# Shared-expert chunks in two alternating pairs of PSUM banks, begun one step sooner, with the inputs ahead of the outputs

**Profile.** How to read it: one execution, slowest core, us unless ns; L and a number is a source line. 1 busy time by engine, 2 the same in 40 slices (tenths; PEclk the granted TensorE clock), 3 DMA queues, 4 the chain that set the end, 5 groups by cost and what they waited for, 6 DMA issues and landing times.

```text
span 705.6 us, 24579 instructions
## 1 busy us (share of the span) xinstructions
PE 583.2 (83%) x8258; PEld 485.2 (69%) x8258; DVE 515.7 (73%) x2067; ACT 481.8 (68%) x1325; POOL 474.4 (67%) x622
## 2 busy tenths in 40 slices
PE   1899999999999783888888888766568999999393
PEld 0678888888888672666565656544558998889272
DVE  2898999889888622579999998654756776667273
ACT  3799999999899841577786777655236776666032
POOL 3667899999989963242677676454614777677573
PEclk9999999999999975899999999976899999999697
DMA  8420000001100001234455646322667566672393
GB/s 285 127 56 2 2 4 3 2 3 31 40 2 4 2 1 46 55 85 126 148 177 170 187 145 185 118 91 90 200 204 227 156 172 197 174 206 94 132 334 131
DMA packets 53641, 77.81 MB, mean 110 GB/s; under 512 B 8456, under 2 KB 42512, under 8 KB 52880
## 3 DMA queue, kind: packets, MB, share of 16 engines
q1 hardware_dynamic: 42768, 56.50, 27.2%
q0 software_dynamic: 7632, 16.87, 6.7%
q10 hardware_dynamic: 3120, 2.88, 1.2%
HBM read 48.62 MB, written 27.49 MB: 108 GB/s over the span
## 4 chain that ended last, share of the span: by engine, by line
PE 23%; DVE 18%; issue 9%; POOL 3%; ACT 3%; SPq 2%; DMA 1%; DVEq 0%; ACTq 0%; POOLq 0%
PE bank L2282 6%; DVE mnx L1541 4%; PE bank L2311 4%; PE bank L2300 2%; PE bank L2251 2%; DVE we_lo L1581 2%; PE bank L1766 2%; SPq L1314 1%; PE bank L1919 1%; POOL ya L2101 1%; PE bank L2292 1%; PE bank L1838 1%; DVE min_hl L1548 1%; PE bank L1815 1%; DVE min_hl L1550 1%
## 5 line engine op out<-in xcount | busy, mean ns | idle before, releaser
L2093 POOL DMA_INDIRECT y_rows<-front,ix x95 | 93.7, 987 | 52.2 <-DVE ix L2197 26.3
L566 ACT ACTIVATE sc<-sc,mn 128x128 f32<-128x128 f32 x256 | 82.6, 417 | 2.4 <-DVE mn L785 2.4
L1390 POOL DMA_INDIRECT x_rows<-rows,slot_ix x64 | 65.1, 1017 | 16.4 <-issue 13.2
L2118 ACT ACTIVATE gT<-bank 128x512 f16<-128x512 f16 x95 | 56.3, 594 | 26.8 <-DVE eh_lo L2201 21.9
L785 DVE CUSTOM_DVE_ANT_0 sc<-bank,rel 128x128 f32<-128x128 f32 x256 | 57.6, 286 | 0.8 <-issue 0.5
L794 DVE TENSOR_TENSOR pT_lo<-bank,pT_hi 128x512 f16<-128x512 f32 x64 | 43.2, 676 | 4.9 <-ACT pT_hi L573 4.8
L2193 DVE COPY front<-bank 128x256 f32<-128x256 f32 x63 | 26.8, 425 | 22.9 <-PE bank L2311 22.1
L969 PE MATMUL bank<-hT,w_hi 128*128 128x128 f16 x384 | 42.1, 223 | 1.2 <-POOL hT L376 0.9
L1541 DVE TENSOR_REDUCE mnx<-bank 128x4 f32<-128x512 f32 x64 | 39.6, 682 | 3.9 <-PE bank L1815 3.8
L573 ACT ACTIVATE pT_hi<-bank 128x512 f16<-128x512 f32 x64 | 38.5, 604 | 4.5 <-PE bank L928 4.2
L928 PE MATMUL bank<-ident,sc 128*128 128x128 f32 x256 | 39.4, 277 | 1.1 <-DVE k_lo L775 1.1
(11 more groups left out here) (318 smaller groups left out, 2340.8 us busy)
## 6 DMA issues: line engine op xcount, KB each, us to landing
east<-in_experts SPq DMA_DIRECT2D x32, 384.0 KB, 3.3
hT<-x_rows SPq DMA_DIRECT2D x95, 129.0 KB
rows<-xhl SPq DMA_DIRECT2D x16, 512.0 KB, 4.0
hT<-y_rows SPq DMA_DIRECT2D x16, 512.0 KB, 5.5
x_rows<-pad_block SPq DMA_DIRECT2D x32, 129.0 KB, 2.8
wst<-in_wcat SPq DMA_DIRECT2D x8, 256.0 KB, 7.5
front<-in_ctx_t SPq DMA_DIRECT2D x16, 128.0 KB, 2.7
out<-fin ACTq DMA_DIRECT2D x16, 128.0 KB, 4.8
```

Of the source, the lines that this page charges most:

```text
L566: done = act.activation(sc[:, g, j], sc[:, g, j], ACT.Exp, bias=mn[:, n % 2, g, j:j + 1], scale=-1.0)
L1390: pool.indirect_dma_start(shared.x_rows, bass.IndirectOffsetOnAxis(ap=slot_ix[:, n, k:k + 1], axis=0), rows4[:, q, k], None).then_inc(shar ...
L2093: pool.indirect_dma_start(c.y_rows, bass.IndirectOffsetOnAxis(ap=ix[:, n % IX], axis=0), yo[:, n % YO], None, bounds_check=NDEST - 1, oob_ ...
L2118: act.activation(gT[:, n % U], GT_BANK[n % len(GT_BANK)], ACT.Copy).then_inc(gt_r, 1)
```

**Starting point.**

| what | value |
| --- | --- |
| median of 3 runs | 708.65 us (708.06 to 709.45) |
| profiled execution | 707.37 us, span 705.6 us |
| mean granted TensorE clock | 0.943 of full speed |
| TensorE matmul busy | 583.2 us (83%) |
| VectorE busy | 515.7 us (73%) |
| ScalarE busy | 481.8 us (68%) |
| GpSimd busy | 474.4 us (67%) |
| first input product of a shared chunk (L1919) | at 437.9 us |
| last input product of a shared chunk (L1919) | at 521.7 us |
| first gather of the expert stage on SyncE (L2077) | at 519.65 us |
| first transpose of the expert stage on TensorE (L2300) | at 525.7 us |

**Reference program.**

```python
x = layernorm(x + self_attention(x))
x = layernorm(x + cross_attention(query=x, key=ctx, value=ctx))      # 16 heads
# feed-forward:
topk_idx, topk_w = route(x)                                          # 4 of 32 experts
mixed  = sum over the chosen experts of topk_w * down(silu(gate(x)) * up(x))
sg = silu(einsum('bsh,ih->bsi', x, shared_gate_w))                   # shared expert, width 256
su = einsum('bsh,ih->bsi', x, shared_up_w)
shared = einsum('bsi,hi->bsh', sg * su, shared_down_w)
x = layernorm(x + mixed + shared)
```

**Patch.** Chunks use two pairs of banks in turn. Even chunks use GU0 and GU1 as before, odd chunks GU2 and GU3, which take a turn in the banks of the score groups 2 and 3. The semaphores stay one for each tile of a chunk, and the new `parity` lets a bank's turn skip the chunks that use the other pair. FIRST_SH goes from 17 to 16, so chunks 0, 1 and 2 (before: 0 and 1) have their inputs in steps that hold scores, and everything of the shared expert is issued one step sooner. On TensorE, the inputs of a chunk now come ahead of the output of the chunk before it in each step.

```diff
--- before.py
+++ after.py
@@ -31,7 +31,7 @@
 EW = 6 * EI
 PIECES = ((0, 1, 2), (3, 4))
 NCH = NB // 2
-FIRST_SH = 17
+FIRST_SH = 16
 PAD_GROUPS = 4
 LATE_PADS = {8: (16, 24), 15: (24, 32)}
 PAD_PARTS = 16
@@ -101,8 +101,8 @@
 
 
 class Turns:
-    def __init__(self, orders, lags, reads, emptied, counts={}, every={}):
-        self.orders, self.lags, self.reads, self.emptied, self.counts, self.every = orders, lags, reads, emptied, counts, every
+    def __init__(self, orders, lags, reads, emptied, counts={}, every={}, parity={}):
+        self.orders, self.lags, self.reads, self.emptied, self.counts, self.every, self.parity = orders, lags, reads, emptied, counts, every, parity
 
     def wait(self, pe, use, n):
         i = n + self.lags[use]
@@ -113,7 +113,7 @@
                 prev = order[k % len(order)]
                 tile = i + k // len(order) - self.lags[prev]
                 each = self.every.get(prev, 1)
-                if 0 <= tile < self.counts.get(prev, NB) and (tile + 1) % each == 0:
+                if 0 <= tile < self.counts.get(prev, NB) and (tile + 1) % each == 0 and tile % 2 == self.parity.get(prev, tile % 2):
                     pe.wait_ge(self.emptied[prev], self.reads.get(prev, 1) * (tile + 1) // each)
                     break
 
@@ -1207,12 +1207,13 @@
         o_bank, shared_banks = banks[4], banks[0:4] + banks[5:8]
         o_heads = o_bank[:].rearrange("p (h d) -> p h d", h=NH)
 
+        GU = ["GU0", "GU1", "GU2", "GU3"]
         LAGS = {"XT": 0, "XPQ": 2, "XPK": 2, "XPV": 3, "S0": 3, "S1": 3, "S2": 3, "S3": 3, "MT": 3, "T0": 3, "T1": 3, "T2": 3, "T3": 3,
-                "OT": 4, "XT2": 5, "XWO": 5, "TX": 6, "LG": 6, "CN": 7, "GU0": FIRST_SH, "GU1": FIRST_SH, "SD": FIRST_SH + 1}
+                "OT": 4, "XT2": 5, "XWO": 5, "TX": 6, "LG": 6, "CN": 7, **{u: FIRST_SH for u in GU}, "SD": FIRST_SH + 1}
         ORDERS = [["S0", "TX", "LG", "T0"],
                   ["S1", "XT2", "T1", "GU1"],
-                  ["S2", "XPV", "T2"],
-                  ["S3", "MT", "T3"],
+                  ["S2", "XPV", "T2", "GU2"],
+                  ["S3", "MT", "T3", "GU3"],
                   ["OT", "GU0"],
                   ["XPQ", "CN", "XWO"],
                   ["XPK", "XT", "SD"]]
@@ -1220,13 +1221,18 @@
         sc_bank, scT_bank = [room[f"S{g}"] for g in range(NG)], [room[f"T{g}"] for g in range(NG)]
         x2_ready = sem("x2_ready")
         assert all(room[u] is bank for u, bank in (("XPQ", banks[6]), ("XPK", banks[7]), ("XPV", banks[2])))
-        filled = {u: c.front_filled[u] if u in c.front_filled else sem(f"xps_{u}") for u in LAGS}
-        emptied = {u: x2_ready if u == "XWO" else c.front_emptied[u] if u in c.front_emptied else sem(f"xrd_{u}") for u in LAGS}
-        wait_turn = Turns(ORDERS, LAGS, {"XPK": 2, "GU0": 2, "GU1": 2}, emptied, {"GU0": NCH, "GU1": NCH, "SD": NCH}, {"CN": 2}).wait
+        filled = {u: c.front_filled[u] if u in c.front_filled else sem(f"xps_{u}") for u in LAGS if u not in GU[2:]}
+        emptied = {u: x2_ready if u == "XWO" else c.front_emptied[u] if u in c.front_emptied else sem(f"xrd_{u}") for u in LAGS if u not in GU[2:]}
+        emptied |= {"GU2": emptied["GU0"], "GU3": emptied["GU1"]}
+        wait_turn = Turns(ORDERS, LAGS, {"XPK": 2} | {u: 2 for u in GU}, emptied, {u: NCH for u in (*GU, "SD")}, {"CN": 2},
+                          {u: j // 2 for j, u in enumerate(GU)}).wait
         shhi_r, shlo_r = sem("shhi_r"), sem("shlo_r")
 
-        def gate_up(b, j):
-            return room[f"GU{b}"][:, j * D:(j + 1) * D].rearrange("p (k t) -> p k t", k=KT)
+        def half_of(n, b):
+            return GU[2 * (n % 2) + b]
+
+        def gate_up(n, b, j):
+            return room[half_of(n, b)][:, j * D:(j + 1) * D].rearrange("p (k t) -> p k t", k=KT)
 
         def flipped(u):
             return room[u][:].bitcast(F16)[:, 0:2 * D].rearrange("p (s k t) -> p s k t", s=2, k=KT)
@@ -1494,7 +1500,7 @@
                     if live(n, NCH):
                         act.wait_ge(filled[f"GU{b}"], n + 1)
                         wait(act, shlo_r, n)
-                        act.activation(shid[:, b], gate_up(b, 0), ACT.Silu).then_inc(emptied[f"GU{b}"], 1)
+                        act.activation(shid[:, b], gate_up(n, b, 0), ACT.Silu).then_inc(emptied[f"GU{b}"], 1)
 
                 def sh_high(n):
                     if live(n, NCH):
@@ -1698,7 +1704,7 @@
                 def sh_mult(n, b):
                     if live(n, NCH):
                         dve.wait_ge(emptied[f"GU{b}"], 2 * n + 1)
-                        dve.tensor_tensor(shid[:, b], gate_up(b, 1), shid[:, b], ALU.mult).then_inc(emptied[f"GU{b}"], 1)
+                        dve.tensor_tensor(shid[:, b], gate_up(n, b, 1), shid[:, b], ALU.mult).then_inc(emptied[f"GU{b}"], 1)
 
                 def sh_low(n):
                     if live(n, NCH):
@@ -1910,13 +1916,13 @@
 
                 def sh_in(n, b):
                     if live(n, NCH):
-                        wait_turn(pe, f"GU{b}", n)
+                        wait_turn(pe, half_of(n, b), n)
                         for j, col in enumerate((C_SG, C_SU)):
                             for m in range(KT):
                                 t = 0
                                 for x_, y_ in ((0, 0), (1, 0), (0, 1)):
                                     for k in range(KT):
-                                        done = pe.matmul(gate_up(b, j)[:, m], W[x_][:, k, col + m * P:col + (m + 1) * P], shared.xT[:, 2 * n + b, y_, k],
+                                        done = pe.matmul(gate_up(n, b, j)[:, m], W[x_][:, k, col + m * P:col + (m + 1) * P], shared.xT[:, 2 * n + b, y_, k],
                                                          start=t == 0, stop=t == 5)
                                         t += 1
                         done.then_inc(filled[f"GU{b}"], 1)
@@ -1947,9 +1953,9 @@
                     scores_T(i - 3, (2, 3))
                     out_proj(i - 5)
                     x1_T(i)
-                    sh_out(i - FIRST_SH - 1)
                     sh_in(i - FIRST_SH, 0)
                     sh_in(i - FIRST_SH, 1)
+                    sh_out(i - FIRST_SH - 1)
                 for u in ("CN", "LG", "GU0", "GU1"):
                     pe.wait_ge(emptied[u], {"CN": NB // 2, "LG": NB, "GU0": 2 * NCH, "GU1": 2 * NCH}[u])
                 pe.wait_ge(xpv_rd, NB)
```

**After the run.** The edit cost 0.96% of the run time.

| what | before | after |
| --- | --- | --- |
| median | 708.67 us (707.76 to 711.78, 12 runs) | 716.14 us (710.62 to 721.23, 12 runs) |
| profiled execution, span | 707.37 us, 705.6 us | 714.16 us, 712.4 us |
| mean granted TensorE clock, profiled | 0.943 | 0.934 |
| busy us of TensorE, VectorE, ScalarE, GpSimd | 583.2, 515.7, 481.8, 474.4 | 587.9, 516.4, 484.4, 475.7 |

The ratio of after to before is 1.0096, 95% interval 1.007 to 1.0122: the kernel became about 0.96% slower. No engine has new work: TensorE runs 8258 matmuls in both kernels, and its 4.7 us more of busy time go with the lower clock. The rest went into waits.

A forecast was written before the change was run, and what follows sets the result against it. The prediction took the last pair's routing, with scatters and SyncE's gathers behind it, to set the end. It summed 4.1 + 2.5 + 1.5 - 3 = +5.1 us to 713.6 us, range 707.5 to 718.0.

The forecast's parts named there:

- the prediction's sum of +5.1 us: Whole kernel: 4.1 for step 16, 2.5 for step 17, 1.5 for steps 18 to 20, less 3 for sooner gates.
- What sets the end: Last pair's routing, then scatters, then SyncE's gathers release TensorE; ending the shared chunks one step sooner gives nothing directly.
- One chunk beside one more step of scores, +4.1 us: Step 16 now carries a chunk beside scores; claimed to cost about 4.1 us, 15.0 instead of 10.92.
- The output in step 17, +2.5 us: Step 17 adds chunk 0's output (TensorE 1.47 us) and VectorE's add and low part (0.69 each): about +2.5 us.
- -3 us because ScalarE's gates start sooner: Steps 18 to 20: gates start one output (1.47 us) sooner, counted as 1 us per step.
- +1.5 us by an add that waits longer: Steps 18 to 20: output behind next inputs, VectorE's add still ahead of the products; +0.5 us per step.
- The prediction's way to a faster kernel, 704.7 us: Steps 16 and 17 cost 1 us each, steps 18 to 20 gain 2 each; faster by over 0.2%: chance 0.20.

**Why the prediction was right, and the term that missed.**

The main cause: the change puts the inputs of one more chunk of the shared expert, and the output of another, into steps 16 and 17, which the cross-attention's scores already fill. From one step's first score reduction to the next they grew by 3.99 and 2.17 us, both at full clock, and they lie ahead of the routing of the last pair of tiles, on which the expert stage waits for its rows. With the earlier start alone the kernel was slower too (ratio to before 1.0069, 1.0026 to 1.0112); with the new banks and order but the old start no loss is shown (1.0032, 0.9987 to 1.0078). The later steps gave nothing back, in part because of one badly placed VectorE add: moving it gave back 0.7%. In all the kernel went from 708.67 to 716.14 us, ratio 1.0096 (1.007 to 1.0122); 713.6 was forecast, and the prediction's sum of +5.1 us on 708.65 gives 713.75.

- **What sets the end: right.** The prediction said that the routing of the last pair and SyncE's gathers behind it set the end, and that the shared chunks only had to keep ahead. The first of the last 8 scatters moved from 505.63 to 513.37 us, by 7.7, and the span by 6.8. Before the change the last inputs of the shared expert ended just as SyncE's next gather was due (521.90 and 521.94 us); now they end sooner, and nothing came of it: the first 8 gathers take 3.66 us in both. From the gather that releases TensorE (540.44 us before, 547.07 after) to the end it took 165.16 and 165.33 us.
- **One chunk beside one more step of scores, +4.1 us: right.** Measured +3.99 (10.93 to 14.92 us). Every kernel that began at step 16 shows 14.89 to 14.92; the one with the new banks and order but the old start has 10.93 again. The mechanism is the chain inputs (2.87 us), then ScalarE, then VectorE, and only then the next scores. The choice of the pair can't matter in step 16, where chunk 0 has the old pair in every kernel. In all, two pairs instead of one, with the early start and the old order, changed nothing that shows (1.0077 against 1.0069).
- **The output in step 17, +2.5 us: right in size.** Measured +2.17 at full clock; a second execution took 18.19 us instead of 17.15, with a granted clock of 0.91, which is +3.2. The three durations that the prediction named for this term (1.47, 0.69 and 0.69 us) add up to 2.85, so the term was rounded down.
- **Steps 18 to 20, -3 us because ScalarE's gates start sooner, and +1.5 us by an add that waits longer: this missed.** A net -1.5 was forecast; from step 18's first reduction to GpSimd's subtraction for tile 15 it was +0.10 us in one execution and +2.3 in another. The add, which adds a chunk's output to its tiles, stands in VectorE's list ahead of the next chunk's gate-times-up products. It waits for the output, and the output now stands behind the inputs. Behind those products wait ScalarE's float16 copy of them (the high part) and the normalization that the routing needs. Between 420 and 535 us the add waited 12.6 us for TensorE instead of 7.0, and the copy 19.9 us for VectorE instead of 5.9; these are sums of all such waits, on the path or not. With the add moved behind the products the copy waited 9.3 and 8.9 us, these steps took 42.32 and 43.72 us instead of 47.50 and 49.73, and side by side the ratio fell from 1.0114 to 1.0044. Of these 5.2 and 6.0 us, 2.0 and 4.1 are TensorE's busy time for the same matmuls; an estimate for the add is what is left, 3.2 and 1.9 us against the 1.5 that were put down.
- **Whether the gates gave their 3 us isn't shown.** With the add moved, these steps are 3.7 to 5.1 us shorter than in the kernel before (47.40). But there the add waits 7.0 us too, and it wasn't moved there. And TensorE was busy 3.4 and 2.0 us less with the same 397 matmuls, at clocks of 0.88 and 0.84 against 0.78. An estimate from these numbers: about 1.7 us in both executions is left for earlier gates and moved add together.
- **Together.** With the add moved, the whole way from step 16 to the scatter is 88.81 and 89.54 us, against 88.64 before and 95.11 and 98.34 in the changed kernel. There steps 16 and 17 cost 5.2 and 4.6 us, the later steps give about as much back, and that kernel stands at 1.003 (0.9988 to 1.0073) and 1.0044 (1.0011 to 1.0076). The prediction's way to a faster kernel, 704.7 us, wanted the two steps to cost 1 us each; even that kernel doesn't reach it.
- **How much is the clock.** Among executions whose mean granted clock lay between 0.932 and 0.936, the kernel before took 708.79 to 711.66 us (7 executions, median 710.32), the changed kernel 713.13 to 717.73 (5, median 714.16), and the one with the add moved 708.46 to 712.9 (11, median 711.35). So about 3.8 us of the change's cost stand at an equal clock. The rest goes with a lower mean clock (0.931 against 0.942 over all executions compared); whether the new waits lowered it isn't told apart.
- **What stays open.** The new order without the earlier start has later steps of 52.18 us, longer than any other. Its clock in step 18 was 0.70 against 0.88 before; how much is the add and how much the clock isn't told apart. Two pairs alone, and the moved add with the old start, were not tried. And 1.27 us of the profiled difference arose ahead of step 16, in code that is the same in both.

TensorE can't slip the output past the inputs: on the Trainium skill's page "TensorE: Matmul & The Clock Gate", section "Step-by-step: what each phase is for", only weight loads are pulled ahead and matmuls keep their program order. The trace agrees: in step 17 the inputs run from 443.96 us for 2.68 us, and the output starts at 446.64.

**What to carry to other kernels.**

In a pipeline where each engine works a fixed list in order, moving an instruction on one engine moves every wait for it on the others: after a swap on TensorE, look on VectorE and ScalarE for what consumes the moved result, and for what stands behind that consumer. Work that seems to fit into idle time of TensorE can cost its full length, and the hand-over of its banks (2.87 us of matmuls cost 3.99 here), when the next step's first product waits for those banks. Before work is started sooner, look which wait ends last: here the stage behind was fed by the routing, and ending the shared expert earlier bought nothing.

**What the runs showed of the hardware.**

TensorE's granted clock accounts for a good part of the difference between single executions. The same code ran step 17 (from its first score reduction to the next step's) in 17.15 us at clock 1.00 and in 18.19 at 0.91, and with the start alone 236 matmuls took 16.17 us at 0.83 instead of 13.03. Half a clock is 1.2 GHz, full is 2.4. In step 17 of the changed kernel TensorE idles 2.0 us for the minima of the scores, and with the start alone the same idle time (2.00 us, until 437.13) was followed by a drop: a pair of 128x256 products took 0.38 us at 438.63 and 0.63 at 439.17. In the changed kernel's profiled execution none came. The times of the changed kernel spread with it: 710.62 to 721.23 us in 12 runs, with mean clocks of 0.939 and 0.925 at the two ends. The Trainium skill's page "TensorE: Matmul & The Clock Gate", section "What's actually happening", has the clock follow recent activity, with a switching point that varies from run to run; these rows agree.

Where the shared expert began a step sooner and had its inputs ahead of its outputs, TensorE had little work between the first of the last 8 scatters and the first gather: 54 matmuls, at clocks of 0.72, 0.87, 0.74 and 0.94 in four executions. The kernels with only one of the two had 102 or 120 matmuls there and clocks of 0.98 to 1.00. Stretches of the changed kernel (window in us, length, busy us and number of instructions of PE, PEld, DVE, ACT and POOL, granted clock, share and GB/s of the DMA engines):

```profile
515.00:520.00 5.00, 1.48 (x13) 1.11 (x12) 3.13 (x9) 0.66 (x2) 3.97 (x4) 0.93 0.83 235
520.00:525.00 5.00, 2.72 (x12) 1.66 (x12) 1.35 (x3) 0.63 (x1) 2.98 (x3) 0.50 0.88 297
525.00:530.00 5.00, 1.09 (x9) 0.77 (x10) 3.55 (x20) 0.47 (x1) 0.00 (x0) 0.50 0.50 138
```

and of the kernel before, nearly at full clock from its first scatter of the last 8 to its first gather:

```profile
505.63:519.65 14.02, 9.10 (x132) 8.53 (x131) 6.53 (x14) 2.79 (x6) 7.84 (x8) 0.99 0.72 219
```

In the profiled execution the low clock cost nothing that shows, since SyncE's gathers were the limit there; TensorE's first tiles ran at half clock while it waited for them anyway.
